# TensorE adds x and the second expert's rows in PSUM, and VectorE the first expert's rows on top

## The chip, the cores and the metric

The kernel runs on one core of one Trainium2 chip. The metric is the device time of one execution in microseconds (us); less is better. The core's engines are TensorE (PE, with its weight loads PEld), VectorE (DVE), ScalarE (ACT), GpSimd (POOL) and SyncE (SP), the last of which only issues DMAs here.

## What is computed

A macaron block over 2048 tokens of width 128, in float32: a mixture-of-experts layer added with weight one half, attention with 16 heads, and a second mixture-of-experts layer with the same weights.

```
x = x + 0.5 * ffn(layernorm(x), Wr, Wg, Wu, Wd)      # 9 experts, the best 2 of each token
x = x + attention(layernorm(x), ...)
x = x + 0.5 * ffn(layernorm(x), Wr, Wg, Wu, Wd)
```

In `ffn`, each token gets two expert outputs, y1 and y2, of 128 values, and two routing weights w1 and w2 that sum to one. What this change is about is the last sum of each layer, `x + 0.5*w1*y1 + 0.5*w2*y2`, called the combine below. `wts[:, 0]` holds 0.5*w1 and `wts[:, 1]` holds 0.5*w2, one number for each partition and each of the 16 row tiles.

## The kernel before, in words

The 2048 rows lie in SBUF as `X`: 128 partitions by 16 row tiles (`NT`) of 128 columns. Every engine has its own program, written by hand, and the engines wait for each other by semaphores; the order of work on an engine is the order in which its code is written.

A mixture-of-experts layer has these stages. The norm and the routing put each pair of token and expert in a slot; 36 tiles of 128 slots (`MAIN_TILES`) are then worked through, one after the other. For each tile GpSimd gathers its rows from DRAM (L801), TensorE transposes them (L671), multiplies by the gate and up weights (L679) and by the down weights (L688), ScalarE copies the transposed rows (L727) and the weights of the expert (L735), computes the gate's silu (L741) and copies the result to `yt` (L754), VectorE multiplies gate and up (L782), and GpSimd scatters `yt` back to the tokens' places in `y_dram` (L808). Gathers and scatters share GpSimd's queue in a fixed order. After the last scatter has landed GpSimd sets `y_done` (L835), and SyncE brings `y_dram` back by eight DMAs (L849), one for each piece of two row tiles (`PIECES` is 8), each with its own semaphore `y_in[q]`. `Y[:, FIRST]` are then the rows y1, `Y[:, SECOND]` the rows y2.

The combine before the change, for each piece q:

- ScalarE (`combine_scalar`, L854) waits for `y_in[q]` and multiplies the two tiles of y2 by their weights, in place (L860).
- VectorE (`combine_vector`, L863) waits for `y_in[q]` and adds y1 times its weight to `X` (L868).
- GpSimd (`combine_gpsimd`, L882) waits for both and adds the scaled y2 to `X` (L887). The last piece is added by VectorE instead (L874).

In the first layer VectorE does this between the statistics of the next norm: `ahead(...)` at L889 lets it run four pieces of the combine, then the statistics of piece 0 (L420, one for each row tile), then piece 4, the statistics of piece 1, and so on. The statistics of a piece wait until GpSimd has done its part of it. After the last ones come the aggregates (L423), a few short steps (L427 to L433), and the normalised rows `XN` (L437 on VectorE, and three tiles on GpSimd, L512). TensorE meanwhile runs `fold_tensor` (products of the attention's weights, L910 to L918), waits for six finished pieces, and runs 18 matmuls over zeros (`keep_warm`, L535) whose results nobody reads. It then transposes `XN` (L547) and computes the products of the attention's projections (L937), with which the stage that prepares the attention begins.

In the second layer there is no norm behind the combine; each finished piece is sent to the output by SyncE (L1462), and the kernel ends when the eight output DMAs have landed.

Of the kernel before, what the change touches and what calls it, by code (L numbers as in the profile page):

```python
# [36 lines left out]
P = 128  # L37
# [28 lines left out]
H = 16  # L66
# [114 lines left out]
def macaron_block(nc, ins, const, rope_cos, rope_sin, attn_w, attn_b, attn_rows, out):  # L181
    with ExitStack() as ctx:
# [124 lines left out]
        denom_done = sem("denom_done")  # L307
# [19 lines left out]
        class FfnSems:  # L327
            def __init__(self, n):
# [27 lines left out]
                self.xq = sem(f"{n}_xq")  # L356
                self.x_last = sem(f"{n}_x_last")
# [22 lines left out]
        nmax_T = sem("nmax_T")  # L380
# [6 lines left out]
        m_T = sem("m_T")  # L387
# [10 lines left out]
        pow_done = sem("pow_done")  # L398
# [295 lines left out]
        def experts_tensor(pe, s):  # L694
# [20 lines left out]
            with pe.If(load_few(mybir.EngineType.PE) == 0):  # L715
# [3 lines left out]
                for j in range(MAIN_TILES, SLOT_TILES):  # L719
                    tile(j, j % RING, more=min(2, SLOT_TILES - 1 - j))  # L720

        def experts_scalar(act, s):
# [20 lines left out]
            def tile(j, more=2):  # L743
# [10 lines left out]
                nc.scalar.copy(yt[:, j % RING, :], PS[:, Y_BANK[j % 2], 0:D]).then_inc(s.y, 1)  # L754

# [98 lines left out]
        def combine_scalar(act, s, f):  # L854

            act.wait_ge(s.wts, 1)
            for q in range(PIECES):
                act.wait_ge(s.y_in[q], 16 * (f + 1))
                for i in range(PT * q, PT * (q + 1)):
                    last = nc.scalar.activation(Y[:, SECOND, i, :], Y[:, SECOND, i, :], ACT.Copy, scale=wts[:, 1, i:i + 1])  # L860
                last.then_inc(s.z, 1)

        def combine_vector(dve, s, f, q):  # L863

            dve.wait_ge(s.wts, 1)
            dve.wait_ge(s.y_in[q], 16 * (f + 1))
            for i in range(PT * q, PT * (q + 1)):
                last = nc.vector.scalar_tensor_tensor(X[:, i, :], Y[:, FIRST, i, :], wts[:, 0, i:i + 1], X[:, i, :], ALU.mult, ALU.add)  # L868
            if q < PIECES - 1:
                last.then_inc(s.x1, 1)  # L870
            else:
                dve.wait_ge(s.z, PIECES)
                chain(dve, last)
                nc.vector.tensor_tensor(X[:, piece(q), :], X[:, piece(q), :], Y[:, SECOND, piece(q), :], ALU.add).then_inc(s.x_last, 1)  # L874

        def x_updated(eng, s, q):
            if q < PIECES - 1:
                eng.wait_ge(s.xq, q + 1)
            else:
                eng.wait_ge(s.x_last, 1)  # L880

        def combine_gpsimd(pool, s):  # L882

            for q in range(PIECES - 1):
                pool.wait_ge(s.z, q + 1)
                pool.wait_ge(s.x1, q + 1)
                nc.gpsimd.tensor_tensor(X[:, piece(q), :], X[:, piece(q), :], Y[:, SECOND, piece(q), :], ALU.add).then_inc(s.xq, 1)  # L887
# [675 lines left out]
```

## Time and profile before

| | us |
|---|---|
| median of 3 runs | 796.01 |
| lowest, highest | 794.21, 796.44 |
| the profiled execution, its own time | 796.48 |
| its span, from the first to the last instruction | 794.7 |
| TensorE busy (share of the span) | 686.8 (86%) |
| ScalarE busy | 624.6 (79%) |
| VectorE busy | 455.8 (57%) |
| GpSimd busy | 192.0 (24%) |
| mean granted TensorE clock, as a share of 2.4 GHz | 0.938 |

Times within the trace are counted from the start of the span. The stages, by the places of their lines in the trace: the first layer until 137 us, its combine and the statistics from 137 to 153 us, the rest of the norm and the preparation of the attention to about 197 us, the attention to about 650 us, the second layer to 775 us, its combine and the output from there to the end. TensorE's clock has two levels, 2.4 GHz (shown as 1.00) and 1.2 GHz (shown as 0.50); a value between the two is a stretch with some of each.

### The profile page before, as it was taken

The numbers are of one execution on the slowest core, as the hardware profiler recorded it, in microseconds if no ns is written. First come the engines' busy times: TensorE is split into PE (matmuls) and PEld (weight loads), VectorE is DVE, ScalarE is ACT, GpSimd is POOL, SyncE is SP. The second block draws the span as 40 slices with busy tenths as digits, with TensorE's granted clock in tenths as the row PEclk, the third lists the DMA queues.
The fourth block names the chain that finished last, engine by engine and source line by source line (L and its number), as shares of the span: only waits on it lengthen the run. The fifth ranks groups of instructions, "written<-read, shape, count | busy, mean of one in ns | idle before, by whom it ended". The sixth has DMA issues, their size and how long they took to land.

```text
span 794.7 us, 14559 instructions
## 1 busy us (share of the span) xinstructions
PE 686.8 (86%) x4858; PEld 336.8 (42%) x4863; DVE 455.8 (57%) x619; ACT 624.6 (79%) x880; POOL 192.0 (24%) x196
## 2 busy tenths in 40 slices
PE   7389993496899999999999999999999994999920
PEld 5279992152222222222222222322222244799920
DVE  3612221876756966876696687669668648322203
ACT  4557870432899999999999999999999965678712
POOL 5167776365000000000000000000000001577772
PEclk9989996698899999999999999999999997899975
DMA  9611111334210110011011001001100000111114
GB/s 299 215 41 47 52 48 50 111 106 140 72 51 8 40 41 24 19 42 35 9 38 40 23 18 40 33 9 39 40 0 0 1 1 34 54 51 46 52 47 159
DMA packets 23675, 43.18 MB, mean 54 GB/s; under 512 B 4226, under 2 KB 15590, under 8 KB 22416
## 3 DMA queue, kind: packets, MB, share of 16 engines
q1 hardware_dynamic: 17872, 30.51, 11.6%
q0 software_dynamic: 4608, 8.93, 3.9%
q10 hardware_dynamic: 1152, 3.20, 1.2%
q8 instruction: 23, 0.38, 0.2%
q14 instruction: 20, 0.16, 0.1%
HBM read 30.76 MB, written 12.32 MB: 54 GB/s over the span
## 4 chain that ended last, share of the span: by engine, by line
PE 72%; ACT 8%; issue 6%; DMA 5%; DVE 5%; POOL 1%; ACTq 1%; SPq 0%; POOLq 0%; DVEq 0%
PE PS L1276 26%; PE PS L1249 19%; PE PS L679 13%; ACT shared L1317 7%; PE PS L688 6%; PE PS L937 3%; DMA shared<-y_dram 2%; DMA y_dram<-shared,idx 1%; POOL y_dram L808 1%; DMA xn_dram<-XN 1%; PE PS L491 1%; PE PS L671 1%; PE PS L535 1%; DVE X L868 1%; DMA Wr<-in_L_ffn_Wr 1%
## 5 line engine op out<-in xcount | busy, mean ns | idle before, releaser
L1317 ACT ACTIVATE shared<-PS 128x1024 f32<-128x1024 f32 x480 | 443.5, 1108 | 4.9 <-PE PS L1249 3.4
L1276 PE MATMUL PS<-shared,vslot 128*32 128x512 f32 x1920 | 257.1, 608 | 0.1
L1249 PE MATMUL PS<-qslot,kslot 64*128 64x512 f32 x1024 | 205.0, 464 | 7.9 <-ACT shared L1317 7.7
L1249 PEld LDWEIGHTS PS<-qslot,kslot 64*128 64x128 f32 x1024 | 86.8, 185 | 250.4 <-ACT shared L1317 244.3
L512 POOL TENSOR_SCALAR XN<-X,mv,rstd 128x128 f32<-128x128 f32 x9 | 7.3, 820 | 496.9 <-DVE shift L469 491.6
L679 PE MATMUL PS<-xgT,wcur 128*128 128x128 f32 x864 | 110.7, 279 | 1.8 <-ACT xgT L727 1.8
L782 DVE TENSOR_TENSOR hidT<-PS,sg 128x384 f32<-128x384 f32 x72 | 40.2, 558 | 123.9 <-PE PS L679 119.2
L1363 DVE SCALAR_TENSOR_TENSOR XNT<-XNT,cosT 128x2048 f32<-128x2048 f32 x48 | 110.0, 2292 | 1.6
L679 PEld LDWEIGHTS PS<-xgT,wcur 128*128 128x128 f32 x864 | 103.1, 193 | 2.9 <-issue 2.9
L801 POOL DMA_INDIRECT shared<-xn_dram,idx x72 | 69.6, 967 | 42.1 <-issue 14.9
L1372 DVE STREAM_TRANSPOSE sg<-PS 128x512 f32<-128x512 f32 x16 | 11.5, 717 | 118.9 <-PE PS L1276 118.9
L808 POOL DMA_INDIRECT y_dram<-shared,idx x72 | 72.0, 1001 | 27.7 <-issue 15.2
L735 ACT COPY wcur<-Wgu 128x704 f32 x72 | 55.9, 779 | 15.1 <-DVE woff L613 6.2
L1276 PEld LDWEIGHTS PS<-shared,vslot 128*32 128x32 f32 x1920 | 38.0, 108 | 70.1 <-issue 68.5
L688 PE MATMUL PS<-Wd,hidT 128*128 (+1 forms) x432 | 60.2, 275 | 0.1
L688 PEld LDWEIGHTS PS<-Wd,hidT 128*128 128x128 f32 (+1 forms) x432 | 53.9, 192 | 0.5 <-issue 0.5
L1347 DVE TENSOR_SCALAR cosT<-PS 128x1024 f32<-128x1024 f32 x32 | 39.1, 1221 | 12.1 <-PE PS L1249 11.4
L860 ACT ACTIVATE shared<-shared,wts 128x128 f32<-128x128 f32 x32 | 11.0, 394 | 39.2 <-DMA shared<-y_dram 39.0
L535 PE MATMUL PS<-zeros_b 128*128 128x512 bf16 x52 | 21.0, 583 | 23.7 <-POOL X L887 21.9
L727 ACT COPY xgT<-PS 128x128 f32<-128x128 f32 x72 | 19.1, 265 | 28.0 <-PE PS L671 27.9
L741 ACT ACTIVATE sg<-PS 128x384 f32<-128x384 f32 x72 | 35.3, 490 | 5.1 <-PE PS L679 4.1
L1358 DVE SCALAR_TENSOR_TENSOR cosT<-sinT,cosT 128x2048 f32<-128x2048 f32 x16 | 36.7, 2293 | 0.6
(175 smaller groups left out, 518.0 us busy)
## 6 DMA issues: line engine op xcount, KB each, us to landing
kslot<-k_dram SPq DMA_DIRECT2D x30, 256.0 KB
shared<-y_dram SPq DMA_DIRECT2D x16, 256.0 KB, 5.4
qslot<-q_dram SPq DMA_DIRECT2D x31, 128.0 KB
xn_dram<-XN SPq DMA_DIRECT2D x4, 512.0 KB, 6.3
k_dram<-shared SPq DMA_DIRECT2D x4, 512.0 KB, 3.1
q_dram<-shared SPq DMA_DIRECT2D x8, 256.0 KB, 2.8
Wgu<-in_L_ffn_Wg SPq DMA_DIRECT2D x1, 1584.0 KB, 9.5
Wgu<-in_L_ffn_Wu SPq DMA_DIRECT2D x1, 1584.0 KB, 13.8
```

Source lines behind the costliest of these rows:

```text
L679: last = nc.tensor.matmul(PS[:, bank, n * P:(n + 1) * P], wcur[:, r % WEIGHTS, half, n * P:(n + 1) * P], xgT[:, r % 2, :], start=True, sto ...
L688: last = nc.tensor.matmul(PS[:, Y_BANK[r % 2], 0:D], hidT[0:w, r % 2, n, :], wd[0:w, bass.ds(off + n * D, D)], start=(n == 0), stop=(n == ...
L735: nc.scalar.copy(wcur[:, j % WEIGHTS, :, 0:F], w[:, bass.ds(off, 2 * F)].rearrange("p (g n) -> p g n", g=2)).then_inc(s.wcur, 1)
L782: nc.vector.tensor_tensor(hidT[:, r % 2, :, :].rearrange("p n t -> p (n t)"), PS[:, UP_BANK[r % 2], 0:HC * P], sg[:, r % 2, :], ALU.mult). ...
L801: nc.gpsimd.indirect_dma_start(xg[:, j % RING, :], None, xn_dram[f], bass.IndirectOffsetOnAxis(idx[:, 0, j:j + 1], 0)).then_inc(s.xg[j % F ...
L808: nc.gpsimd.indirect_dma_start(y_dram[f], bass.IndirectOffsetOnAxis(idx[:, 1, j:j + 1], 0), yt[:, j % RING, :], None, bounds_check=NO_ROW ...
L1249: last = nc.tensor.matmul(PS[:, TAKE * (t % BUFS) + j, :], kslot[rows, r, kt * P:(kt + 1) * P].bitcast(F32R), qslot[rows, r, c_ // RG * CH ...
L1276: last = nc.tensor.matmul(PS[32 * c_:32 * c_ + 32, V_BANK[r], :], weights, powers, start=(at == 0), stop=(at == NT - 1))
L1317: nc.scalar.activation(EXP[:, u:u + TAKE, :], PS[:, b:b + TAKE, :], ACT.Exp, scale=LN2).then_inc(exped, 1)
L1347: nc.vector.tensor_scalar(U[:, k * TAKE * CH:(k + 1) * TAKE * CH], PS[:, b:b + TAKE, :].rearrange("p b n -> p (b n)"), LOWEST, None, ALU.m ...
L1358: step(2, nc.vector.scalar_tensor_tensor(U, POW, -MAGIC, U, ALU.add, ALU.subtract))
L1363: step(8 - k, nc.vector.scalar_tensor_tensor(EV, EV, HORNER[k], U, ALU.add, ALU.mult))
```

## The change

The sum is built in another order and by other engines. The eight PSUM banks hold it, bank q for piece q.

- TensorE (`combine_tensor`): as soon as all tiles of the experts are through, it writes x into PSUM by eight matmuls with the identity as weights, 256 columns each. When `y_in[q]` arrives it adds the two tiles of y2, each by a matmul whose weights are a diagonal matrix of w2.
- ScalarE (`diagonal_scalar`): makes the sixteen diagonal matrices, the identity scaled row by row, into `XN`, which is free then. One is made in each of the tiles 8 to 23 of the experts' loop, behind the copy to `yt`.
- VectorE: one instruction a row tile, y1 times its weight plus the PSUM sum, written to `X`.
- GpSimd and ScalarE have nothing left in the combine. The pieces are all finished by VectorE, and whoever waits for a piece waits for `s.x1`.
- In the first layer VectorE now runs one piece of the combine ahead of the statistics, beside the piece it is at, where it ran three ahead.
- The 18 matmuls over zeros now follow the combine's matmuls on TensorE and wait for the first finished piece; they write bank 0.
- Some semaphores are merged: the steps of VectorE's exponential are counted in eighths (`STEPS` 8 for 7) where a separate `pow_done` was, likewise `denom_done` in `o_norm`, `nmax_T` in `norms`, `m_T` in `m_score`.

```diff
@@ TensorE, tail of the experts that is not taken here @@
                 for j in range(MAIN_TILES, SLOT_TILES):
                     tile(j, j % RING, more=min(2, SLOT_TILES - 1 - j))
+                pe.wait_ge(s.y, SLOT_TILES)
+
+        FIRST_DIAGONAL = 8
@@ ScalarE, experts_scalar, tile(j) @@
                 nc.scalar.copy(yt[:, j % RING, :], PS[:, Y_BANK[j % 2], 0:D]).then_inc(s.y, 1)
+                if FIRST_DIAGONAL <= j < FIRST_DIAGONAL + NT:
+                    diagonal_scalar(act, s, j - FIRST_DIAGONAL)
@@ the combine @@
-        def combine_scalar(act, s, f):
-
-            act.wait_ge(s.wts, 1)
+        def summed(i):
+            return PS[:, i // PT, i % PT * P:(i % PT + 1) * P]
+
+        def diagonal_scalar(act, s, i):
+
+            if i == 0:
+                act.wait_ge(s.wts, 1)
+                act.wait_ge(s.xn_out, 32)
+            last = nc.scalar.activation(XN[:, i, :], ident, ACT.Copy, scale=wts[:, 1, i:i + 1])
+            if i == NT - 1:
+                last.then_inc(s.diagonals, 1)
+
+        def combine_tensor(pe, s, f):
+
+            pe.wait_ge(s.y, MAIN_TILES)
             for q in range(PIECES):
-                act.wait_ge(s.y_in[q], 16 * (f + 1))
+                nc.tensor.matmul(PS[:, q, 0:PT * P], ident, X[:, piece(q), :].rearrange("p i d -> p (i d)"), start=True, stop=False)
+            pe.wait_ge(s.diagonals, 1)
+            for q in range(PIECES):
+                pe.wait_ge(s.y_in[q], 16 * (f + 1))
                 for i in range(PT * q, PT * (q + 1)):
-                    last = nc.scalar.activation(Y[:, SECOND, i, :], Y[:, SECOND, i, :], ACT.Copy, scale=wts[:, 1, i:i + 1])
+                    last = nc.tensor.matmul(summed(i), XN[:, i, :], Y[:, SECOND, i, :], start=False, stop=i % PT == PT - 1)
                 last.then_inc(s.z, 1)
 
         def combine_vector(dve, s, f, q):
 
             dve.wait_ge(s.wts, 1)
             dve.wait_ge(s.y_in[q], 16 * (f + 1))
+            dve.wait_ge(s.z, q + 1)
             for i in range(PT * q, PT * (q + 1)):
-                last = nc.vector.scalar_tensor_tensor(X[:, i, :], Y[:, FIRST, i, :], wts[:, 0, i:i + 1], X[:, i, :], ALU.mult, ALU.add)
-            if q < PIECES - 1:
-                last.then_inc(s.x1, 1)
-            else:
-                dve.wait_ge(s.z, PIECES)
-                chain(dve, last)
-                nc.vector.tensor_tensor(X[:, piece(q), :], X[:, piece(q), :], Y[:, SECOND, piece(q), :], ALU.add).then_inc(s.x_last, 1)
+                last = nc.vector.scalar_tensor_tensor(X[:, i, :], Y[:, FIRST, i, :], wts[:, 0, i:i + 1], summed(i), ALU.mult, ALU.add)
+            last.then_inc(s.x1, 1)
 
         def x_updated(eng, s, q):
...
+            eng.wait_ge(s.x1, q + 1)
-
-        def combine_gpsimd(pool, s):
...
@@ the attention, TensorE @@
-                    pe.wait_ge(pow_done, n * SLOTS + (r + 1))
+                    pe.wait_ge(pow_step, (n * SLOTS + (r + 1)) * STEPS)
@@ VectorE's program @@
-            layernorm_vector(dve, aln, ahead(lambda q: combine_vector(dve, S[0], 0, q), lambda q: x_updated(dve, S[0], q), PT, 3))
+            layernorm_vector(dve, aln, ahead(lambda q: combine_vector(dve, S[0], 0, q), lambda q: x_updated(dve, S[0], q), PT, 1))
@@ ScalarE's program, in both layers @@
-            combine_scalar(act, S[0], 0)
@@ TensorE's program @@
             fold_tensor(pe)
-            pe.wait_ge(S[0].xq, PIECES - 2)
-            keep_warm(18)
+            pe.wait_ge(folded, 1)
+            combine_tensor(pe, S[0], 0)
+            pe.wait_ge(S[0].x1, 1)
+            keep_warm(18, 0)
...
             experts_tensor(pe, S[1])
+            combine_tensor(pe, S[1], 1)
@@ GpSimd's program, in both layers @@
-            combine_gpsimd(pool, S[0])
```

How the rows stand on VectorE at the first layer's combine. `X<-shared,wts,X` is y1 times its weight added to `X`, `BN_STATS` the statistics. Before:

```order
L868 SCALAR_TENSOR_TENSOR X<-shared,wts,X 128x128 [waits y_in3,f0_wts]
L868 SCALAR_TENSOR_TENSOR X<-shared,wts,X 128x128
L420 BN_STATS stats<-X 128x6 [waits f0_xq]
L420 BN_STATS stats<-X 128x6
L868 SCALAR_TENSOR_TENSOR X<-shared,wts,X 128x128 [waits y_in4,f0_wts]
L868 SCALAR_TENSOR_TENSOR X<-shared,wts,X 128x128
...
L868 SCALAR_TENSOR_TENSOR X<-shared,wts,X 128x128 [waits y_in7,f0_wts]
L868 SCALAR_TENSOR_TENSOR X<-shared,wts,X 128x128
L874 TENSOR_TENSOR X<-X,shared 128x256 [waits vstep,f0_z]
L420 BN_STATS stats<-X 128x6 [waits f0_xq]
```

And now:

```order
L887 SCALAR_TENSOR_TENSOR X<-shared,wts,PS 128x128 [waits f0_z,y_in1,f0_wts]
L887 SCALAR_TENSOR_TENSOR X<-shared,wts,PS 128x128
L415 BN_STATS stats<-X 128x6 [waits f0_x1]
L415 BN_STATS stats<-X 128x6
L887 SCALAR_TENSOR_TENSOR X<-shared,wts,PS 128x128 [waits f0_z,y_in2,f0_wts]
L887 SCALAR_TENSOR_TENSOR X<-shared,wts,PS 128x128
L415 BN_STATS stats<-X 128x6 [waits f0_x1]
L415 BN_STATS stats<-X 128x6
```

Before, eight statistics stood behind the last addition; now four do, and the statistics no longer wait for GpSimd (`f0_xq`) but for VectorE's own count (`f0_x1`), while each piece waits for TensorE (`f0_z`).

On TensorE at the same place, before, `PS<-zeros_b` being the matmuls over zeros:

```order
L918 MATMUL PS<-aw,ctT 128x128
L535 MATMUL PS<-zeros_b 128x512 [waits f0_xq]
L535 MATMUL PS<-zeros_b 128x512 x17
L547 MATMUL PS<-cst,XN 128x128 [waits ln_a_xn] x3
```

And now:

```order
L922 MATMUL PS<-aw,ctT 128x128
L873 MATMUL PS<-X,cst 128x256 [waits f0_y,folded]
L873 MATMUL PS<-X,cst 128x256 x7
L878 MATMUL PS<-shared,XN 128x128 [waits y_in0,f0_diagonals]
L878 MATMUL PS<-shared,XN 128x128
...
L878 MATMUL PS<-shared,XN 128x128 [waits y_in7]
L878 MATMUL PS<-shared,XN 128x128
L530 MATMUL PS<-zeros_b 128x512 [waits f0_x1]
L530 MATMUL PS<-zeros_b 128x512 x17
```

The matmuls over zeros moved behind the combine's 24 matmuls.

On ScalarE, in one of the tiles 8 to 23 of the experts' loop, now (before, the row of L865 was not there):

```order
L752 COPY shared<-PS 128x128 [waits f0_y_ps]
L865 ACTIVATE XN<-cst,wts 128x128 [waits f0_xn_out,f0_wts]
L739 ACTIVATE sg<-PS 128x384 [waits f0_hid,f0_gate]
L725 COPY xgT<-PS 128x128 [waits f0_up,f0_xgT_ps]
```

Each of these sixteen activations delays the silu behind it.

## Rows read from the trace of the kernel before

**Rows 1.** The page: the granted TensorE clock in 40 slices, in tenths.
```profile
PEclk9989996698899999999999999999999997899975
```
**Rows 2.** Timeline, the end of the second layer's experts (start, us, engine, line, idle before).
```profile
760.55 0.27 ACT L754 COPY shared<-PS 128x128 f32<-128x128 f32 x1 [0.73 <-PE PS L688]
772.46 0.98 POOL L808 DMA_INDIRECT y_dram<-shared,idx  x1 [0.30 <-issue]
```
**Rows 3.** Groups by line, ScalarE, 690 to 740 us: the experts' loop.
```profile
L727 ACT COPY xgT<-PS 128x128 f32<-128x128 f32 x24 | 6.4, 265 | 6.8 <-PE PS L671 6.6
```
**Rows 4.** Timeline, the first layer's combine and statistics.
```profile
143.52 1.41 ACT L860 ACTIVATE shared<-shared,wts 128x128 f32<-128x128 f32 x4 [1.83 <-DMA shared<-y_dram]
148.36 0.96 DVE L868 SCALAR_TENSOR_TENSOR X<-shared,wts,X 128x128 f32<-128x128 f32 x2
149.37 3.98 PE L535 MATMUL PS<-zeros_b 128*128 128x512 bf16 x10 [21.94 <-POOL X L887]
151.04 1.64 DVE L420 BATCH_NORM_STATS2 stats<-X 128x6 f32<-128x128 f32 x8
152.71 0.38 DVE L423 BATCH_NORM_AGGREGATE mv<-stats 128x2 f32<-128x6 f32 x4
155.38 3.59 DVE L437 TENSOR_SCALAR XN<-X,mv,rstd 128x128 f32<-128x128 f32 x13
155.78 1.93 PE L547 MATMUL PS<-cst,XN 128*128 128x128 f32 x8 [0.92 <-DVE XN L437]
```
**Rows 5.** L849 in 137.7:138.2 (pieces 1, 2) and 778.4:778.6 (6, 7): issues, time to landing.
```profile
L849 SPq DMA_DIRECT2D shared<-y_dram x2: 463/466/469, 137.7 to 138.2; - x2
DMA to landing us min/median/max: 3.3/4.3/5.3
L849 SPq DMA_DIRECT2D shared<-y_dram x2: 469/469/469, 778.0 to 778.5; - x2
DMA to landing us min/median/max: 6.6/6.7/6.8
```
**Rows 6.** TensorE, 128-column f32 products: timeline at 43 us, then chain at 757 us.
```profile
43.47 2.90 PE L679 MATMUL PS<-xgT,wcur 128*128 128x128 f32 x12 [0.45 <-ACT xgT L727]
757.49 1.35 PE PS L679 x12
```
**Rows 7.** VectorE prices: timeline at 778 us, then lines L926, L874 (durations min/median/max).
```profile
778.34 0.62 DVE L868 SCALAR_TENSOR_TENSOR X<-shared,wts,X 128x128 f32<-128x128 f32 x2 [18.90 <-DMA shared<-y_dram]
L926 DVE TENSOR_TENSOR bv_rows<-bv_rows,PS x1: 277/277/277, 124.5 to 124.5; 128x128 f32<-128x128 f32 x1
L874 DVE TENSOR_TENSOR X<-X,shared x2: 425/426/426, 150.7 to 787.0; 128x256 f32<-128x256 f32 x2
```
**Rows 8.** Chain of waits at the end.
```profile
777.46 6.42 DMA shared<-y_dram
785.33 1.57 DVE X L868 x2
787.00 0.42 DVE X L874
```
**Rows 9.** Windows: us, busy of PE PEld DVE ACT POOL, then granted clock, DMA share.
```profile
151.00:153.00 2.00, 2.00 (x7) 0.73 (x6) 1.97 (x13) 0.00 (x0) 0.00 (x0) 0.57 0.00 0
187.00:190.00 3.00, 0.39 (x1) 0.09 (x1) 3.00 (x1) 0.39 (x1) 3.00 (x1) 1.00 0.84 280
192.00:194.00 2.00, 1.78 (x5) 0.68 (x5) 1.41 (x10) 0.00 (x0) 0.00 (x0) 0.50 0.46 99
651.00:654.00 3.00, 3.00 (x14) 3.00 (x15) 0.69 (x1) 0.55 (x2) 0.00 (x0) 0.51 0.00 0
784.00:787.00 3.00, 0.00 (x0) 0.00 (x0) 2.90 (x7) 1.94 (x6) 1.90 (x3) 0.50 0.41 141
```
**Rows 10.** Window 300:400 us, the attention, same columns; PE, 157 to 185 us, by line.
```profile
300.00:400.00 100.00, 99.05 (x694) 28.39 (x694) 68.75 (x51) 99.55 (x109) 0.00 (x0) 1.00 0.08 29
L937 PE MATMUL PS<-XNT,aw 128*128 128x512 f32 x48 | 22.0, 599 | 0.0
```

More of the change, by code:

```diff
@@ L355, in __init__ @@
                 self.x1 = sem(f"{n}_x1")
-                self.xq = sem(f"{n}_xq")
-                self.x_last = sem(f"{n}_x_last")
+                self.diagonals = sem(f"{n}_diagonals")
         S = [FfnSems("f0"), FfnSems("f1")]
@@ L989, in prepare_tensor @@
             pe.wait_ge(v_done, NC)
-            nc.tensor.transpose(PS[0:1, 2, 0:P], nmax[:, :], ident).then_inc(nmax_T, 1)
+            nc.tensor.transpose(PS[0:1, 2, 0:P], nmax[:, :], ident).then_inc(norms, 1)
             keep_warm(10, 4)
@@ L1037, in prepare_vector @@
             nc.vector.tensor_reduce(nmax[:, :], PS[:, 1, :], AX.X, ALU.max).then_inc(nmax_done, 1)
-            dve.wait_ge(nmax_T, 1)
+            dve.wait_ge(norms, UNITS + 1)
             chain(dve, nc.vector.tensor_reduce(nrow[:, :], PS[0:1, 2, 0:P].rearrange("p (c m) -> p m c", m=2 * H), AX.X, ALU.max))
@@ L1137, in maxima_tensor @@
                 last = nc.tensor.transpose(PS[:, 0, b * P:(b + 1) * P], smax[:, b, :], ident)
-            last.then_inc(m_T, 1)
+            last.then_inc(m_score, 1)
             pe.wait_ge(m_out, 16 * (1 + RG * SLOTS))
@@ L1328, in attention_scalar @@
                 exps(H // SLOTS, e)
+        STEPS = 8
         def attention_vector(dve):
-            STEPS = 7
             def head_values(h, r):
@@ L1344, in copy_scores @@
                 if k == 0 and not (isinstance(h, int) and h == 0):
-                    dve.wait_ge(pow_done, h)
+                    dve.wait_ge(pow_step, h * STEPS)
                 b = TAKE * (t % BUFS)
@@ L1363, in powers @@
                     step(8 - k, nc.vector.scalar_tensor_tensor(EV, EV, HORNER[k], U, ALU.add, ALU.mult))
-                nc.vector.scalar_tensor_tensor(EV, EV, HORNER[0], POW, ALU.add, ALU.mult).then_inc(pow_done, 1)
+                nc.vector.scalar_tensor_tensor(EV, EV, HORNER[0], POW, ALU.add, ALU.mult).then_inc(pow_step, 1)
             def finish(h, r):
@@ L1370, in finish @@
                 if not (isinstance(h, int) and h == 0):
-                    dve.wait_ge(o_norm, h)
+                    dve.wait_ge(o_norm, 2 * h)
                 nc.vector.transpose(Oq[:, :], PS[:, V_BANK[r], :]).then_inc(o_copied, 1)
@@ L1377, in divide @@
                 dve.wait_ge(o_copied, h + 1)
-                nc.vector.reciprocal(denom[:, :], t[:, :, HD]).then_inc(denom_done, 1)
-                dve.wait_ge(denom_done, h + 1)
+                nc.vector.reciprocal(denom[:, :], t[:, :, HD]).then_inc(o_norm, 1)
+                dve.wait_ge(o_norm, h * 2 + 1)
                 nc.vector.tensor_tensor(A[:, :, cols], t[:, :, 0:HD], bc(denom[:, :].unsqueeze(2), [P, NT, HD]), ALU.mult).then_inc(o_norm, 1)
@@ L1410, in project_tensor @@
         def project_tensor(pe):
-            pe.wait_ge(o_norm, H)
+            pe.wait_ge(o_norm, 2 * H)
             pe.wait_ge(exped, H * len(ACT_TAKES))
```

16 lines of the change are left out of this document (1 added, 15 removed).

## The prediction

> **What bounds the kernel now.** I read the page first for the size of things. The granted clock is full in all slices of the attention and at half in the very last one, where the second combine is [rows 1]. Then I went to the places that the change touches. The attention is ScalarE's: in 300 to 400 us it is busy for 99.55 of 100 us and TensorE for 99.05 [rows 10]; nothing of the change can shorten it. In a layer of experts, the end is GpSimd's. The last tile's result is copied at 760.55, but the last scatter starts only at 772.46 [rows 2], because gathers and scatters stand in one queue and GpSimd is never idle in it for longer than its own issue gaps. So between the last product and the return of the rows there are 12 us in which TensorE and ScalarE have nothing to do.
>
> What can move are two short stretches, each from the landing of the rows to the last `X`. In the first layer the aggregates of the norm start at 152.71 [rows 4], and everything after hangs on them. In the second the chain goes from a DMA that lands at 777.46 + 6.42 = 783.9 through additions of VectorE to L874, which ends at 787.42, and then to the last output DMA [rows 8]. What these stretches cost beyond the landings is additions and the competition for them: on VectorE two additions take 0.62 us when GpSimd is not adding [rows 7] and 0.96 us when it is [rows 4]. The eight statistics (1.64 us at 151.04) come after the last addition because they wait for GpSimd [rows 4].
>
> **The change, part by part. The sixteen diagonals** cost ScalarE about what L860 cost, 1.41 us for four, 0.35 each [rows 4]. In a tile (24 of them in 50 us) ScalarE has an idle time of 6.8/24 = 0.28 us before L727 [rows 3]. The loop of tiles 8 to 23 can so grow by 0.07 a tile, about 1.1 us a layer, and by 0.35 x 16 = 5.6 us if no idle time could be used. Both stay under the 12 us of scatters behind the last tile [rows 2], and scatter and copy drift apart from the first tile on. Price: 0. If that cover were gone, it would be the 1.1 us a layer.
>
> **The identity products** (eight of 256 columns) run in the same 12 us. At half clock a product of 128 columns takes 2.90/6 = 0.48 us [rows 6], so eight of twice the width take 7.7 us. Price: 0.
>
> **What ScalarE and GpSimd lose** (32 scalings, 14 additions) was never last by itself, but GpSimd's part held the statistics. Both vanish from the path.
>
> **First layer's combine.** Piece 2 lands at 138.2 + 5.3 = 143.5 [rows 5]; pieces 0 and 1 are done by then. TensorE is at half clock, having idled. A pair of products costs 0.97 and about 0.4 to start, as the idle time of 0.45 before L679 shows [rows 6]: 144.9. From there VectorE has 12 additions and 14 statistics to the end: 12 x 0.31 + 14 x 0.205 = 6.6 us, so 151.5. TensorE by itself would be through with six pairs at 143.5 + 0.4 + 5.8 = 149.7, and two additions and four statistics behind it end at 151.1, so VectorE is just the later one. The aggregates start at 151.5 instead of 152.71: **-1.2 us**. Bounds: -0.7 if an addition from PSUM takes 0.35 and overlaps nothing; -1.7 if TensorE is fast again and instructions overlap as L868's two do.
>
> Here a rule can be weighed. VectorE's 128-column addition with a PSUM operand took 0.277 us (L926), and 256 columns from SBUF alone 0.426 (L874) [rows 7]; 128 columns less at the clock's one element or so a nanosecond leave 0.29, so the rows show no price for PSUM. The Trainium skill ("VectorE: DVE Perf Modes", section on the TRN2 errata) gives a fixed 120 cycles with a PSUM source against 58 without. By that each addition would take 0.065 us more, the first combine would gain 0.2 us and not 1.2, and the whole would come to 796.1. The trace does not agree, and I go by it.
>
> **The matmuls over zeros** start at about 149.7 and no longer at 149.37 [rows 4]. By then TensorE has been busy without a break since 143.9. In the trace of before the clock rose within 151 to 153 us, after these matmuls had run from 149.37 [rows 9], so now it should be up by 149.7; 18 at full clock take 3.8 us, to 153.5. VectorE starts on `XN` at 155.38 - 1.2 = 154.2. They are not in its way. Price: 0.
>
> **Second layer's combine.** The last piece lands at 778.5 + 6.8 = 785.3 [rows 5]. At half clock (0.50 in 784 to 787 [rows 9]) pieces 5, 6 and 7 follow each other from 783.9: 783.9 + 0.4 + 3 x 0.97 = 787.2, two additions to 787.9, which is 0.5 later than 787.42. At full clock a pair takes 2 x 1.35/6 = 0.45 [rows 6], and the landing of piece 7 is what counts: 785.3 + 0.4 + 0.45 + 0.62 = 786.8, 0.6 earlier. The pieces land closely one behind the other, so that TensorE at half clock has hardly a break from the second piece on, which speaks for a rise before the end. I take **-0.3**, and +0.5 and -0.6 as ends.
>
> **Merged semaphores.** One register operation more for each head on TensorE and a few on VectorE, beneath ScalarE's 99.5% [rows 10]. Price: 0; without that cover, 12 x about 0.1 us.
>
> **Sum:** -1.2 - 0.3 = -1.5 us, on the profiled execution's 796.48 (span 794.7 and 1.8 around it) 795.0. That execution was 0.47 above the median of 796.01, which would give 794.5. I say **794.7**. A measurement of this kernel can tell 0.3% (2.4 us) from no change; the expected gain is below it.
>
> **Rivals.**
>
> *A. The clock falls between statistics and projections (ends slower).* TensorE will be idle from about 153.5 to 154.5, then has only short transposes (eight in 1.93 us before [rows 4]), and then comes L937, 22.0 of the 28 us of the stretch on TensorE [rows 10], on the path. For it: the clock was lost in 190 to 194 us after a stretch with few products (0.39 busy in 187 to 190), and again at 651 us, for 3 us with TensorE busy throughout [rows 9]. Against it: an idle time of 0.92 us stood before the transposes already [rows 4]. Price: half of each such 3 us, 1.5, and 3.0 if it happens twice in a row; with the gain of 1.5 that is 796.5 to 798.0, say 797.2. It decides from the point at which the lost clock costs over 1.5 us. The Trainium skill ("TensorE: Matmul & The Clock Gate", section on HAM oscillation) describes just this, waits between groups of matmuls that throttle the engine again and again; no row here shows it at this place.
>
> *B. TensorE is a new link, not a cheaper one.* It stays at half clock at the end and starts late at each landing; additions from PSUM overlap nothing. Then -0.7 + 0.5: 796.3. For it: 0.50 throughout 784 to 787 [rows 9].
>
> *C. Everything overlaps.* TensorE is fast again early in both, VectorE follows each landing, and the clock also treats the stages behind better, by about 1 us, as the 2.2 us between the three runs allow: -1.7 - 0.6 - 1 = -3.3, 793.2.
>
> *D. The change does not do what it says:* the diagonals push ScalarE past the scatters or TensorE past the gathers, 1.1 us a layer: 797.2 with the gain. Against it: rows 2.
>
> **Chances.** Forecast 0.60, A 0.13, B 0.12, C 0.12, D 0.03. The three runs of before lay 2.2 us apart, so a median can be off by one. The range takes in B and most of A and C: 792.8 to 797.2. Faster by over 0.3% (below 793.6): most of C and a sixth of the forecast, 0.20. Slower (above 798.4): less than half of A, with the scatter of the runs, 0.06. The rest, 0.74, is within 0.3%.
>
> **What would show it.** In the profile after: aggregates at about 151.5 from the same landings; `X` additions of about 0.35 us with none of 0.9; no GpSimd in the combines; pairs of diagonal products at 0.9 to 1.0 us where the clock is 0.50; the last addition 1.5 to 2.5 us after the last landing; the last scatter at 772.5 as before. It would be wrong if the experts' loop ends after the scatters, if the granted clock is 0.50 between 155 and 160 us, or if the statistics still trail the last addition by eight.

## The result, and the profile after

| | before | after |
|---|---|---|
| median of 6 runs, us | 795.17 (794.21 to 796.44) | 788.29 (787.41 to 790.18) |
| ratio, 95% interval | | 0.992 (0.990 to 0.9941) |
| profiled execution, us | 796.48 | 789.81 |
| its span, us | 794.7 | 788.0 |
| granted clock, mean | 0.938 | 0.950 |

The forecast was 794.7 us and a range of 792.8 to 797.2. The change gained 6.9 us where the sum had 1.5, and the time is below the range.

The page of the changed kernel: the size, and the granted clock in 40 slices. The mean clock is a little higher than before, but it does not order the times: of the six executions of the changed kernel the fastest (787.41 us) had a mean clock of 0.933 and the slowest (790.18) one of 0.952.

```profile
span 788.0 us, 14743 instructions
PE 708.9 (90%) x4954; PEld 355.9 (45%) x4959; DVE 449.5 (57%) x617; ACT 619.8 (79%) x880; POOL 182.0 (23%) x182
PEclk9989998698899999999999999999999997799995
```

Timeline of the changed kernel at the first combine (start us, us, engine, line, operation, idle time before). These are the places of [rows 4].

```profile
142.94 0.61 DVE L887 SCALAR_TENSOR_TENSOR X<-shared,wts,PS 128x128 f32<-128x128 f32 x2 [0.30 <-PE PS L878]
143.65 5.41 PE L878 MATMUL PS<-shared,XN 128*128 128x128 f32 x24 [0.84 <-DMA shared<-y_dram]
149.12 3.83 PE L530 MATMUL PS<-zeros_b 128*128 128x512 bf16 x17
150.05 0.86 DVE L415 BATCH_NORM_STATS2 stats<-X 128x6 f32<-128x128 f32 x4
150.94 1.17 DVE L418 BATCH_NORM_AGGREGATE mv<-stats 128x2 f32<-128x6 f32 x16
153.61 3.59 DVE L432 TENSOR_SCALAR XN<-X,mv,rstd 128x128 f32<-128x128 f32 x13
154.01 2.05 PE L542 MATMUL PS<-cst,XN 128*128 128x128 f32 x8 [1.06 <-DVE XN L432]
155.88 3.55 PE L941 MATMUL PS<-XNT,aw 128*128 128x512 f32 x4
```

Four statistics stand behind the last addition where there were eight, and the aggregates start at 150.94 instead of 152.71: 1.77 us earlier. Much of that is lost again in the last row. Four projection products took 3.55 us; in the profile of before the same four took 1.96. The same stretch in windows of the changed kernel (us, busy time of PE, PEld, DVE, ACT, POOL, then the granted clock, DMA share and GB/s) shows that the clock was at its lower level, and the second row is the place at 651 us where the clock fell before [rows 9] and does not now:

```profile
156.00:158.00 2.00, 2.00 (x4) 0.97 (x4) 1.20 (x5) 0.59 (x1) 0.19 (x1) 0.50 0.00 0
651.00:654.00 3.00, 3.00 (x29) 3.00 (x28) 1.47 (x3) 1.06 (x3) 0.00 (x0) 1.00 0.00 0
```

The end of the changed kernel, timeline. It answers to [rows 2] and [rows 8].

```profile
771.22 0.98 POOL L808 DMA_INDIRECT y_dram<-shared,idx  x1 [0.30 <-issue]
780.15 4.64 PE L878 MATMUL PS<-shared,XN 128*128 128x128 f32 x24 [0.90 <-DMA shared<-y_dram]
784.03 1.64 DVE L887 SCALAR_TENSOR_TENSOR X<-shared,wts,PS 128x128 f32<-128x128 f32 x6 [0.21 <-PE PS L878]
```

Windows over TensorE's part of it (same columns as above):

```profile
780.00:783.50 3.50, 3.35 (x15) 3.35 (x16) 1.50 (x6) 0.00 (x0) 0.00 (x0) 0.50 0.85 295
783.50:785.00 1.50, 1.29 (x11) 1.10 (x9) 1.28 (x6) 0.00 (x0) 0.00 (x0) 0.92 0.50 178
```

VectorE is done at 785.67, where it was done at 787.42. That is 1.75 us, close to the 1.5 of the forecast, and the span became 6.7 us shorter. So 5 us lie behind the last addition, in a place that the prediction did not look at: between the end of the chain of waits (787.42) and the end of the span (794.7). The output DMAs land 1.9 us after their issue, so the last one of before, issued at 787.45, was in place at 789.3. What the other 5.3 us are stands in the trace under line 182, the `with` statement around the whole kernel, which closes when the engines' programs end. An engine that has done everything runs an instruction called DRAIN there, and then they meet by semaphores. The page and the timeline do not list these instructions, and the chain of before ends at 787.42 without them. First before, then after (durations min/median/max in ns, first and last start in us):

```profile
L182 POOLq DRAIN  x1: 8939/8939/8939, 785.5 to 785.5; - x1
L182 DVEq DRAIN  x1: 439/439/439, 787.0 to 787.0; - x1
L182 SPq DRAIN  x1: 13/13/13, 789.5 to 789.5; - x1
L182 SPq EVENT_SEMAPHORE  x1: 17/17/17, 794.6 to 794.6; - x1
```

```profile
L182 POOLq DRAIN  x1: 7799/7799/7799, 773.5 to 773.5; - x1
L182 DVEq DRAIN  x1: 730/730/730, 785.0 to 785.0; - x1
L182 SPq DRAIN  x1: 13/13/13, 787.8 to 787.8; - x1
L182 SPq EVENT_SEMAPHORE  x1: 17/17/17, 787.9 to 787.9; - x1
```

Before, GpSimd comes to its DRAIN at 785.5 while its last two additions still run. They end at 786.75, and the DRAIN ends at 785.50 + 8.94 = 794.44, which is 7.7 us behind them. SyncE, whose outputs have landed, has been waiting for GpSimd since 789.5. After, GpSimd has no addition; it comes to its DRAIN at 773.5, the DRAIN ends at 781.3, and nobody waits. This could have been read before the prediction: the DRAIN of 8939 ns stood in the trace of before.

The 6.7 us of the two profiled executions, added up:

| | us |
|---|---|
| first combine: aggregates 152.71 to 150.94 | -1.77 |
| clock falls behind it (155.7 to 159.1 us): of the 1.77, 0.26 is left at the attention's last exponential (645.89 to 645.63) | about +1.5 |
| no fall of the clock at 651 us, up to the last scatter (772.46 to 771.22, less those 0.26) | about -1.0 |
| second combine: first load's issue to last output DMA's issue, 12.46 to 12.02 | -0.44 |
| last output DMA's issue to the end of the span, 7.22 to 2.31 | -4.9 |

The other profiles, of the kernels below, bear out three of these rows. From the start of the aggregates to ScalarE's last write of `square_b`, in the preparation of the attention (L1004, at 186.77 before), it takes 34.06 us before and 34.05 to 34.09 in the eleven profiles in which the clock stayed up in between, but 35.65 after: the fall cost 1.6 us. From the attention's last exponential (its end, 647.03 before) to the aggregates of the next norm it takes 13.10 us before and 11.46 to 11.48 in all thirteen others, none of which has the fall at 651 us; of those 1.6 us about 1.0 are left at the last scatter. And from the last output DMA's issue to the end of the span it takes 2.2 to 2.4 us in the ten profiles in which GpSimd has nothing behind its last scatter but a small memset, and 7.2 to 8.0 us in the four in which it has.

### The profile page after: what moved, and what is told of

Same layout as the page of the kernel before. It is cut to its first block, busy times and chain, and to the rows that moved or that the text cites. A ratio compares the mean times of both kernels' runs of the same rounds, so it can differ in the third digit from the quotient of the medians.

```text
span 788.0 us, 14743 instructions
## 1 busy us (share of the span) xinstructions
PE 708.9 (90%) x4954; PEld 355.9 (45%) x4959; DVE 449.5 (57%) x617; ACT 619.8 (79%) x880; POOL 182.0 (23%) x182
## 3 DMA queue, kind: packets, MB, share of 16 engines
q1 hardware_dynamic: 17872, 30.51, 11.9%
## 4 chain that ended last, share of the span: by engine, by line
PE 73%; ACT 8%; issue 6%; DMA 5%; DVE 4%; POOL 2%; ACTq 1%; SPq 0%; POOLq 0%; DVEq 0%
PE PS L1280 26%; PE PS L1253 19%; PE PS L674 13%; ACT shared L1321 7%; PE PS L683 6%; PE PS L941 3%; POOL y_dram L808 2%; DMA shared<-y_dram 1%; PE PS L486 1%; DMA xn_dram<-XN 1%; PE PS L666 1%; DMA y_dram<-shared,idx 1%; DMA qslot<-shared 1%; DMA Wr<-in_L_ffn_Wr 1%; PE PS L497 1%
## 5 line engine op out<-in xcount | busy, mean ns | idle before, releaser
L1352 DVE TENSOR_SCALAR cosT<-PS 128x1024 f32<-128x1024 f32 x32 | 39.1, 1223 | 12.2 <-PE PS L1253 11.9
L1366 DVE SCALAR_TENSOR_TENSOR XNT<-cosT 128x2048 f32<-128x2048 f32 x16 | 36.7, 2293 | 0.6
L1369 DVE SCALAR_TENSOR_TENSOR XNT<-XNT,sinT 128x2048 f32<-128x2048 f32 x16 | 36.7, 2292 | 0.5
```

What stands on the lines that cost most here:

```text
L1352: nc.vector.tensor_scalar(U[:, k * TAKE * CH:(k + 1) * TAKE * CH], PS[:, b:b + TAKE, :].rearrange("p b n -> p (b n)"), LOWEST, None, ALU.m ...
```

## Experiments

The first theory is that the DRAIN is the cause: GpSimd needs some 7.8 us at the end of its program, wherever that lies, and the change put it under the second combine. Its rivals: the gain belongs to the combines themselves, or to the end of another engine (ScalarE, too, lost its part in the combine), or the changed kernel met a better clock. The ratios are against the kernel before on the same chip, whose median was 795.01 beside the first four kernels, 795.29 beside the new combine in the first layer alone, the semaphores, the first of the two with 22 matmuls and TensorE awake, and 794.85 beside the other four. A median of one chip set beside one of another, as the 788.29 of the change, is the weaker comparison.

### The DRAIN put back at the end

GpSimd gets one small memset behind the last addition of VectorE; it reads and changes nothing that is used.

```
             experts_gpsimd(pool, S[1], 1)
+            pool.wait_ge(S[1].x1, PIECES)
+            nc.gpsimd.memset(marker[:, :], 0.0)
```

> The changed kernel, with one instruction more on GpSimd at the very end: it waits for the last finished piece and clears a 128x1 tile. Theory 1 (GpSimd's closing drain lasts about 7.7 us from its last instruction, was the last thing in the kernel before and is hidden in the changed one): the drain now begins when the last addition is done, some 786 us, and ends at about 793.7, so the time is 5 to 6 us over the changed kernel's 788.3, about 794. Theory 2 (the tail shrank because fewer semaphores are there to be reset, or because of the output DMAs): within 0.5 us of the changed kernel.

793.79 us, ratio 0.997 (0.9949 to 0.999). By the medians 5.5 of the 6.9 us are gone again, by the ratios (0.992 and 0.997) 4.0; on the same chip the third experiment, which leaves the DRAIN early, is 7.05 us faster. Profile of this kernel, line 182:

```profile
L182 POOLq DRAIN  x1: 7787/7787/7787, 784.4 to 784.4; - x1
L182 SPq DRAIN  x1: 13/13/13, 786.5 to 786.5; - x1
L182 SPq EVENT_SEMAPHORE  x1: 17/17/17, 792.3 to 792.3; - x1
```

The outputs are as early as in the changed kernel or earlier, SyncE is ready at 786.5, and then waits 5.8 us for 784.4 + 7.8 = 792.2. The time is the 794 that was expected. And some 793.8 is the time that the prediction should have found for a combine that leaves the DRAIN where it was.

### Only the wait

The same without the memset. If the time belonged to an instruction of GpSimd that is being cleaned up after, it would be gone.

```
+            pool.wait_ge(S[1].x1, PIECES)
```

> The changed kernel, with only a wait for the last finished piece at GpSimd's end and no instruction behind it. Theory 1a (the drain takes its 7.7 us from the moment that GpSimd's queue reaches it): about 794, as with the instruction. Theory 1b (it waits for something that the last instructions began, so that idle time before it counts): about 788.5. Theory 2: 788.3.

794.09 us, ratio 0.9984 (0.9965 to 1.0003), within the scatter of the one before.

```profile
L182 POOLq DRAIN  x1: 7667/7667/7667, 783.6 to 783.6; - x1
```

GpSimd's last work ended 12 us before (a memset at 771.31), and the DRAIN still takes 7.7 us. With nothing running it counts from when the queue comes to it, not from the last instruction. A wait at the end of GpSimd's program costs as much as work there.

### Another engine last

Is it the same for any engine? ScalarE waits for the last addition and copies one column.

```
             experts_scalar(act, S[1])
+            act.wait_ge(S[1].x1, PIECES)
+            nc.scalar.copy(warm[:, :], eps[:, :])
```

> Control for the late instruction on GpSimd: the changed kernel, with a wait for the last finished piece and a 128x1 copy at the end of ScalarE's program instead. Theory 1: only GpSimd's drain is long, so 788.3 with at most 0.3 more, since the output DMAs land 1.9 us after the last piece. If any late engine lengthened the end, it would be 794.

786.74 us (four executions), ratio 0.9893 (0.9851 to 0.9936): no cost is seen. That is 1.5 us under the 788.3 expected, from another chip; the change's 0.992 lies inside the interval.

```profile
L182 POOLq DRAIN  x1: 7801/7801/7801, 770.5 to 770.5; - x1
L182 ACTq DRAIN  x1: 208/208/208, 781.9 to 781.9; - x1
L182 SPq EVENT_SEMAPHORE  x1: 17/17/17, 784.2 to 784.2; - x1
```

ScalarE's DRAIN took 0.2 us, VectorE's 0.7 after the change. TensorE's took 1.1 us there, and begins at 783.7, with more than 3 us to the end. Only GpSimd's is long enough to matter.

### The kernel before, with GpSimd released

Now the reverse: nothing of the change, but in the second layer VectorE does GpSimd's seven additions. That is more work on the path.

```
@@ combine_vector @@
-            if q < PIECES - 1:
+            if f == 1 and q < PIECES - 1:
+                dve.wait_ge(s.z, q + 1)
+                chain(dve, last)
+                nc.vector.tensor_tensor(X[:, piece(q), :], X[:, piece(q), :], Y[:, SECOND, piece(q), :], ALU.add).then_inc(s.xq, 1)
+            elif q < PIECES - 1:
@@ GpSimd's program @@
-            combine_gpsimd(pool, S[1])
```

> The kernel before, with one edit: in the second layer VectorE and not GpSimd adds the scaled rows of pieces 0 to 6, as it did for piece 7. No PSUM, no diagonals, all old semaphores. Theory 1: VectorE needs 0.62 + 0.43 us a piece without GpSimd beside it and the last piece is done at about 787.4 as before, GpSimd's drain begins at 775 and is hidden, the span ends 0.4 us after the last landing: 5 us less than before, about 790. Theory 2: no change, 795 to 796.

790.56 us, ratio 0.9934 (0.9916 to 0.9953): 4.45 us from an edit that makes no combine cheaper. From the first load's issue to the last output DMA's it took 12.53 us (12.46 before), and from there to the end of the span 2.3 (7.2 before).

```profile
L182 POOLq DRAIN  x1: 7799/7799/7799, 773.9 to 773.9; - x1
```

This is the strongest single proof of the cause: two thirds of the change's gain by the medians, four fifths by the ratios (0.0066 of 0.0080). About 790 was expected.

### Each layer alone

The new combine in the first layer only (the old functions, under the names `old_...`, and no diagonals in the second), and the reverse. Of each edit the calls are shown.

```
+            old_combine_scalar(act, S[1], 1)
...
-            combine_tensor(pe, S[1], 1)
...
+            old_combine_gpsimd(pool, S[1])
...
```

> The change in the first layer alone; the second layer's combine is the old one, with ScalarE's scalings and GpSimd's additions, and the merged semaphores stay. Theory 1 (the gain beyond the forecast is GpSimd's drain at the end): the drain is last again, and what is left is the first layer's gain, the 1.8 us that the aggregates start earlier, less up to 1.7 where the clock falls behind them: 793.3 to 794.8. Theory 2 (merged semaphores or the first layer's part made the rest): 789 to 790.

794.21 us, ratio 0.9981 (0.9969 to 0.9994). The aggregates start at 151.08, and the median gains 1.1, as expected. GpSimd's DRAIN is last again:

```profile
L182 POOLq DRAIN  x1: 8439/8439/8439, 784.0 to 784.0; - x1
L182 SPq DRAIN  x1: 13/13/13, 787.5 to 787.5; - x1
L182 SPq EVENT_SEMAPHORE  x1: 17/17/17, 792.6 to 792.6; - x1
```

GpSimd's last addition ran from 784.01 to 784.73 here; from its end it is 7.7 us to 792.4, as before.

The reverse:

```
+            old_combine_scalar(act, S[0], 0)
...
-            combine_tensor(pe, S[0], 0)
...
+            old_combine_gpsimd(pool, S[0])
...
```

> The change in the second layer alone; the first layer's combine is the old one, the merged semaphores stay. Theory 1: GpSimd ends at its last scatter, the drain is hidden (4.5 us, as the kernel before with VectorE's additions showed), and the last addition is 0.4 us earlier than with either of the older ways: 795.2 - 4.9 = 790.2, within 0.6. If the two layers' parts are not independent (the first layer's part needed for the second's), less of the gain is left: 792 or more.

790.93 us, ratio 0.995 (0.9931 to 0.9969), with runs from 788.6 to 793.9. That is just above the 789.6 to 790.8 expected. So 1.1 and 3.9 us alone, and 6.9 together. The product of the two ratios is 0.9931, and the intervals of 0.0013 and 0.0019 either way leave room for the change's 0.992. Whether up to 2 us of the change need both layers can't be settled from these.

### The semaphores

The merged counters taken apart again, the combine as changed (two of the places are shown).

```
-            nc.tensor.transpose(PS[0:1, 2, 0:P], nmax[:, :], ident).then_inc(norms, 1)
+            nc.tensor.transpose(PS[0:1, 2, 0:P], nmax[:, :], ident).then_inc(nmax_T, 1)
...
-                    pe.wait_ge(pow_step, (n * SLOTS + (r + 1)) * STEPS)
+                    pe.wait_ge(pow_done, n * SLOTS + (r + 1))
```

> The changed kernel with its four merged semaphores taken apart again. Theory 1: they do nothing to the time, 788.3 within 0.4. Theory 2 (they are part of the gain, by fewer semaphores at the end or by fewer waits in the attention): 790 to 794.

788.22 us, ratio 0.991 (0.9896 to 0.9924), against 788.29 and 0.992. The price of 0 holds, within an interval of 1.1 us either way.

### The clock behind the first combine

The clock fell at 155.7 us in the profiled execution of the changed kernel. TensorE had been idle 1.06 us before the transposes. Is that the cause, and can it be avoided? More matmuls over zeros, until the transposes:

```
-            keep_warm(18, 0)
+            keep_warm(22, 0)
```

> The changed kernel with 22 and not 18 matmuls over zeros behind the first combine, so that TensorE is idle for 0.2 us and not 1.06 before the first transpose. If the idle time there is what let the clock fall at 155.7 in the profiled execution, the clock stays up in 150 to 165 us in this one and the median is 0.3 to 1.5 us lower than the changed kernel's 788.3 (its clock falls in some executions only: it did in the profiled one, and did not in the three profiles of the kernels with a late instruction). If the fall has to do with something else, no change.

787.9 us, ratio 0.9906 (0.9885 to 0.9926). One of its six executions took 3301 us; it is in the median of 787.9 and not in the ratio, and why it took so long no run shows. The median of the other five is 786.57. Timeline of this kernel:

```profile
149.33 4.70 PE L530 MATMUL PS<-zeros_b 128*128 128x512 bf16 x21
154.20 1.93 PE L542 MATMUL PS<-cst,XN 128*128 128x128 f32 x8 [0.18 <-DVE XN L432]
156.08 1.95 PE L941 MATMUL PS<-XNT,aw 128*128 128x512 f32 x4
```

The idle time fell from 1.06 to 0.18 us and the four products from 3.55 to 1.95. But seven other kernels have this stretch as the change has it, with its 18 matmuls (the first three above, the first layer alone, the semaphores, TensorE awake, and the repetition below), and none of their profiles shows a fall here, with idle times before the transposes of 0.62, 1.15, 1.56, 1.72, 1.84, 1.93 and 2.16 us (some matmul records are missing from a trace, so a few of these may be too long). So the 1.06 us do not decide it, and one profile proves little. Three kernels on one chip, with 4, 18 and 22 of them, settle more.

```
-            keep_warm(18, 0)
+            keep_warm(4, 0)
```

> The changed kernel with 4 and not 18 matmuls over zeros behind the first combine: TensorE idles for about 4 us ahead of the first transpose. If idle time there costs the clock, the granted clock is 0.50 for 3.4 us or more somewhere in 153 to 162 us in every execution, the first products run at 0.85 us a record and not 0.43, and the median is 1 to 2 us over the changed kernel's on this chip. If the matmuls over zeros do nothing, no difference.

> The changed kernel itself, as the measure for the other kernels of this call on the same chip: 788.3 within 0.8.

> 22 matmuls over zeros again, now beside the changed kernel on the same chip. If the shorter idle time spares a fall of the clock in some executions: 0.3 to 0.8 us under the changed kernel's median, with its fastest execution no faster than the changed kernel's fastest. Otherwise the same within 0.3.

| matmuls over zeros | us | ratio (95%) | clock in 154 to 158 us |
|---|---|---|---|
| 4 | 790.33 | 0.9939 (0.9917 to 0.9962) | 0.57 |
| 18 (the change again) | 788.00 | 0.9904 (0.988 to 0.9928) | 1.00 |
| 22 | 786.57 | 0.9895 (0.9872 to 0.9918) | 1.00 |

Timeline, then windows of the kernel with 4:

```profile
154.27 2.21 PE L542 MATMUL PS<-cst,XN 128*128 128x128 f32 x8 [4.85 <-DVE XN L432]
156.40 2.60 PE L941 MATMUL PS<-XNT,aw 128*128 128x512 f32 x4
158.84 0.60 PE L542 MATMUL PS<-cst,XN 128*128 128x128 f32 x4
```

```profile
154.00:156.00 2.00, 1.73 (x7) 1.32 (x8) 2.00 (x8) 0.34 (x1) 2.00 (x3) 0.57 0.00 0
156.00:158.00 2.00, 2.00 (x6) 0.94 (x5) 1.46 (x6) 0.84 (x2) 0.45 (x1) 0.57 0.03 8
```

Timeline of the one with 18:

```profile
154.08 1.93 PE L542 MATMUL PS<-cst,XN 128*128 128x128 f32 x8 [1.56 <-DVE XN L432]
155.96 1.96 PE L941 MATMUL PS<-XNT,aw 128*128 128x512 f32 x4
157.75 0.49 PE L542 MATMUL PS<-cst,XN 128*128 128x128 f32 x3
```

And the windows of the one with 22:

```profile
154.00:156.00 2.00, 1.98 (x7) 1.02 (x7) 1.75 (x7) 0.88 (x2) 0.74 (x1) 1.00 0.00 0
156.00:158.00 2.00, 2.00 (x12) 1.29 (x11) 1.47 (x3) 0.58 (x1) 0.00 (x0) 1.00 0.00 0
```

With 4.85 us of idle TensorE the clock is at its lower level for 154.3 to 157.7 us. The transposes begin 0.19 us later than with 18, and the next ones 1.09 later (158.84 and 157.75), so the fall costs 0.9 us here; the way from the aggregates to the last write of `square_b` says the same, 34.95 us against 34.07. The medians lie 2.3 us apart where 1 to 2 were expected, but the intervals overlap, and the spans of the two profiles are 786.7 and 786.8, since the one with 18 had its own longer fall at 185.4 to 205.8 us.

With 22 the median is 1.4 us below 18 on this chip, more than the 0.3 to 0.8 expected, and its fastest execution (785.96) is below the fastest with 18 (786.29), which was not expected. On the other chip the five executions are 1.65 below the kernel with the old semaphores. The intervals overlap in both cases. Part of the difference has nothing to do with the extra matmuls: in the profile of the second kernel with 22 the aggregates start at 149.49 already. Its timeline:

```profile
142.20 4.32 PE L878 MATMUL PS<-shared,XN 128*128 128x128 f32 x24 [1.05 <-DMA shared<-y_dram]
149.49 1.17 DVE L418 BATCH_NORM_AGGREGATE mv<-stats 128x2 f32<-128x6 f32 x16
```

TensorE's products for pieces 2 to 7 begin as piece 2 lands, at 142.20 and not at 143.65 as in the changed kernel's first profile, and from there to the aggregates both take 7.29 us, though the clock rose at 145.1 in the one and at 148.9 in the other. The rows came earlier; the clock did nothing here. TensorE was idle for 1.29 us before the transposes in this profile, in spite of the 22.

So the fall with too few of them is seen and priced at 0.9 us in one profile; that four more gain anything is not shown. The kernel with 22 beats the kernel before clearly (0.9906 and 0.9895), the changed one not measurably.

### TensorE awake at the second combine

The prediction made the second combine depend on TensorE's clock. 58 matmuls over zeros ahead of the identity products keep it at work while the rows travel.

```
         def combine_tensor(pe, s, f):
+            if f == 1:
+                keep_warm(58, 0)
```

> The changed kernel with 58 matmuls over zeros ahead of the second layer's identity products, so that TensorE is busy until about 776 and is at full clock when the rows land. If half clock there costs what the rows say (the pairs of products at 0.86 us and not 0.45 behind the landings of pieces 2 to 7), the last addition ends 0.4 to 0.8 us earlier: 787.7. If the landings alone set the end: 788.3. If the zeros run late and hold the first pair: up to 0.5 slower.

788.09 us, ratio 0.9909 (0.9892 to 0.9925), against 788.29 of the change: no gain. Windows of this kernel over its combine:

```profile
773.50:777.40 3.90, 2.57 (x16) 2.04 (x16) 1.55 (x6) 0.00 (x0) 0.00 (x0) 1.00 0.84 274
777.40:780.80 3.40, 3.19 (x16) 2.90 (x15) 2.08 (x8) 0.00 (x0) 0.00 (x0) 0.50 0.80 279
```

The clock was up for the first pieces, whose products then left TensorE idle for 1.3 of 3.9 us, and fell for the last ones, the only ones that count. From the first load's issue to the last output DMA's it took 12.2 us against 12.02. So this run does not test a fast TensorE at the end; it shows that 58 matmuls ahead of the rows do not give one.

The profiles at hand answer the question nevertheless, since the clock rose at different moments in them. The measure is the time from the landing of the last piece to the end of the last addition (good to 0.1 us):

| TensorE's clock when the last piece lands | profiles | us |
|---|---|---|
| up, for 0.1 to 3.7 us | seven | 1.46, 1.53, 1.54, 1.56, 1.64, 1.67, 1.84 |
| rising within 0.1 us of it | the late memset, the change | 1.87, 2.00 |
| half, up 0.8 us later | TensorE awake | 2.10 |
| half to the end | old semaphores | 2.25 |

Windows of the kernel with the old semaphores, behind its last landing at 781.8:

```profile
781.80:784.10 2.30, 1.52 (x8) 1.22 (x6) 1.77 (x6) 0.00 (x0) 0.00 (x0) 0.50 0.25 86
```

By these eleven profiles a TensorE at full clock when the last piece lands is worth about half a microsecond here; how closely the pieces before it landed differs too, so the size is an estimate. In the changed kernel's profile TensorE had no break from the landing of piece 2 (780.15) to its last product (784.79), at half clock until about 783.7.

## Why the prediction was wrong

**What bounds the kernel: wrong for its end.** The prediction ended the kernel with "L874, which ends at 787.42, and then to the last output DMA". The DMA lands 1.9 us after its issue; the span ended 7.2 us after it. The 5.3 us between were GpSimd's DRAIN.

**"What ScalarE and GpSimd lose (32 scalings, 14 additions) was never last by itself": this is the step that failed.** It holds for GpSimd's additions in the chain of waits, but the end of GpSimd's program was last in the kernel. It had no term in the sum. It was worth 4.9 us between the two profiles, 4.45 by itself (the kernel before with its additions on VectorE) and 5.5 when it is put back (the memset). With the forecast's other terms untouched, 795.0 - 4.9 = 790.1 is what the sum on the profiled execution would have come to; it was 789.81. That the two are so close is partly luck: the combines gained 0.7 us more than forecast, and the two falls of the clock, one that came and one that did not, took 0.5 of it back.

**Diagonals: 0, right.** In the profile after, an activation (L865) takes 0.403 us, a little more than the 0.35 taken. In the first layer the last scatter starts at 134.79, where it started at 134.72, and in the second it is 11.9 us behind the last copy (759.29 and 771.22), as before.

**Identity products: 0, right.** The eight take 5.20 us in the first layer and 3.72 in the second, both before any row has landed.

**First combine: -1.2, measured -1.77** in the pair of profiles; in the ten other profiles with the new combine in the first layer the aggregates start at 149.49 to 151.57, and with the old one at 152.64, 152.71 and 152.88. The mechanism was the one forecast, VectorE's own work behind piece 2, and it begins where forecast (145.01, forecast 144.9). What was mis-sized is that work: twelve additions and fourteen statistics were added up to 6.6 us without an overlap and took 5.93, since two additions and two statistics follow each other every 0.90 us (the additions of pieces 3 to 6 start at 145.93, 146.83, 147.74 and 148.64) and not every 1.03. The bound of -1.7 was met without its condition, a fast TensorE: the clock rose only at 148.9. All additions are between 325 and 349 ns (L887, below), where GpSimd's competition had made some of before 916 ns long. Profile of before, then of after:

```profile
L868 DVE SCALAR_TENSOR_TENSOR X<-shared,wts,X x32: 337/350/916, 140.4 to 786.1; 128x128 f32<-128x128 f32 x32
```

```profile
L887 DVE SCALAR_TENSOR_TENSOR X<-shared,wts,PS x32: 325/342/349, 142.0 to 785.3; 128x128 f32<-128x128 f32 x32
```

The median with one operand in PSUM is 342 ns and the one from SBUF 350, the shortest 325 and 337. The Trainium skill ("VectorE: DVE Perf Modes", section on the TRN2 errata) has a dearer fixed part for a PSUM source; the same operation on the same shape doesn't show it here, so going by the rows was right. The prediction's working of that rule has a slip: at its 0.065 us the twelve additions come to 0.8, which leaves a gain of 0.4 and not 0.2.

**Matmuls over zeros: 0, right** in that they are in nobody's way (149.12 to 152.95, and `XN` from 153.61). For the clock they matter somewhat: with four instead of 18 it fell, for 0.9 us.

**Second combine: -0.3, measured -0.44.** Its last addition ended 2.0 us after the last landing (777.2 + 6.5 = 783.7), within the 1.5 to 2.5 named. The term was right with its mechanism: TensorE ran without a break from piece 2 on, at half clock, and the rise that was argued for came just before the end, at 783.7, so that the last pair ran at full clock (0.92 in 783.5 to 785 us, above). How early the rise comes is luck: in other profiles of the same combine it came before the last landing or not at all, and the end then lay 1.46 to 2.25 us behind the last landing.

**Semaphores: 0, right** within the interval of that run.

**Rivals.** *A* happened in the profiled execution: the granted clock was 0.50 in 156 to 158 us, which the prediction had named as a sign of being wrong, and its cost of 1.6 us is about the 1.5 of its price. In the profiles of seven other kernels with the same stretch it did not happen, so it is a risk of single executions and not the rule, and it is not why the forecast missed. The Trainium skill ("TensorE: Matmul & The Clock Gate", section on HAM oscillation) describes falls that come with waits between groups of matmuls; the run with 4 matmuls over zeros and 4.85 us of idle TensorE agrees, at 0.57. Idle time alone does not explain the fall behind 1.06 us, since the seven profiles with 0.62 to 2.16 us before the transposes have none; what let the clock fall in the one stays open. *B* and *D* did not happen. *C* comes nearest for the combines, with -1.77 and -0.44, and still gives 793.2, since none of the rivals touched the end of the program. The chance of 0.20 for faster rested on *C* and the scatter of the runs; what made the kernel faster was not among the cases.

## What to carry to other kernels

Add up the end of the kernel before anything else: where the chain of waits ends, when the last output lands, when the span ends; a remainder of microseconds is work that the views don't count, and it is to be looked for at the line where the engines' programs end. Let GpSimd's program end first: here its last instruction, or a mere wait, is followed by 7.7 us of DRAIN, and moving seven small additions to a busier engine gained 4.45 us. And look whether an edit did what it was made for before reading its time: TensorE was kept busy ahead of the second combine, its clock had fallen again when it counted, and the unchanged time says nothing of a faster TensorE.

## What the runs showed of the hardware

- GpSimd's DRAIN at the end of its program took 7667 ns where GpSimd had nothing running (the mere wait). It took 7799, 7787, 7801 and 7799 ns (the change, the late memset, ScalarE last, the kernel before with GpSimd released) where a memset of 0.10 us was still to finish when the queue came to it, and 8939 and 8439 ns where additions were. In all of them it ended 7.7 us after the last of GpSimd's work, or after the queue's arrival where there was none. VectorE's took 0.44 to 0.73 us, ScalarE's 0.01 to 0.72, TensorE's 0.06 to 1.55 and SyncE's 13 ns. Why GpSimd's is so long no run shows.
- The granted clock is not the same from one execution of the same instructions to the next. The fall at 651 us was in the profile of before alone, of fourteen; in the changed kernel the half-clock stretch behind the attention's first stages was 189.8 to 196.6 and 200.1 to 206.9 us in one profile, and a single one from 185.4 to 205.8 in the other; and at the second combine's end the clock rose 3.7 us ahead of the last landing in one profile and not at all in another.
